# Graph attention with residual and norm: two early adjacency groups, three batches of scores ahead

## The diff under test

- The early groups are two instead of three, so each of the eight early loads of adj has 128 KB instead of 192 KB.
- Three batches are scored in the head (`HEAD = 3`). Behind eight of its nine bursts runs an adjacency piece: a whole group (24 steps of two matmuls) or half of one, as `LATER_ADJ` lists.
- `probs` has three buffers. The third lies over `x_nodes` and the raw later adj, which now has one buffer for each of the six groups; the exponentials of batch 2 wait for the split of the group in their place. The rows of x for the residual are loaded again, batch by batch (`x_own`), from a further input `x_rows`.
- The loop has no scores beside its last two aggregations; in the last of them the mix of the batch before stands behind the first aggregation piece.
- The first burst no longer waits for a copy of `ax` out of a score buffer.

```diff
-EARLY_ADJ = 3
+EARLY_ADJ = 2
-HEAD = 2
+HEAD = 3
+LATER_ADJ = ((2, 0, 24), (3, 0, 24), (4, 0, 12), (4, 12, 24), (5, 0, 24), (6, 0, 12), (6, 12, 24), (7, 0, 24))
...
+            x_nodes = load_tile("x_nodes", [P, NCH, B * C])
+            load_tile("unused", [P, HEAD * NCH * N - 3 * EARLY - NCH * B * C - LATER * NCH * P])
+            adj_raw = load_tile("adj_raw", [P, LATER, NCH * P])
+        probs = sb("probs", [P, HEAD, NCH, N])
...
             def load_adj(group):
                 n = group - EARLY_ADJ
-                if n >= RAW_ADJ:
-
-                    sp.wait_ge(adj_split, n - RAW_ADJ + 1)
-                sp.dma_start(adj_raw[:, n % RAW_ADJ, :], adjT[n]).then_inc(adj_landed[n % RAW_ADJ], 16)
+                sp.dma_start(adj_raw[:, n, :], adjT[n]).then_inc(adj_landed[n], 16)
+
+            def load_x_own(b):
+                if b < 2:
+
+                    sp.wait_ge(ax_ready, NCH)
+                else:
+
+                    sp.wait_ge(residual_added, b - 1)
+                sp.dma_start(x_own[:, b % 2, :, :], x_rows[b]).then_inc(x_own_landed[b % 2], 16)
...
+            load_adj(2)
+            load_x(1)
             load_adj(3)
             load_adj(4)
-            load_x(1)
             load_adj(5)
             double_k(0)
             load_adj(6)
...
                     pe.wait_ge(qk_split, batch * HALVES + HALVES)
-                if j == 1 and batch == 0:
-
-                    pe.wait_ge(ax_copied, 1)
-                elif j == 3 and batch + 1 < B:
+                if j == 3 and batch + 1 < B:
...
-            def adj_times_x(group):
-
-                pe.wait_ge(ax_copied, group)
+            def adj_times_x(group, first, end):
...
+                products = [(a, k, right) for k in range(NCH) for right in (xn_high, xn_low)]
+                products += [(b, k, xn_high) for k in range(NCH)]
+                if first == 0:
+
+                    pe.wait_ge(ax_copied, group)
+                    pe.wait_ge(adj_rounded, n + 1)
+                for at in range(first, end):
+                    left, k, right = products[at]
+                    if at == 2 * NCH:
+                        pe.wait_ge(adj_split, n + 1)
                     for h in range(HALVES):
...
-            group = EARLY_ADJ
             for b in range(HEAD):
                 for i in range(BURSTS):
                     score_burst(b, i)
-                    if group < NCH:
-                        adj_times_x(group)
-                        group += 1
+                    if b * BURSTS + i < len(LATER_ADJ):
+                        adj_times_x(*LATER_ADJ[b * BURSTS + i])

             for b in range(LAST):
-                if b > 0:
+
+                scored = b + HEAD <= B
+                if b > 0 and scored:
                     mix_batch(b - 1)
                 for i in range(BURSTS):
                     aggregate(b, i)
+                    if i == 0 and not scored:
+                        mix_batch(b - 1)
                     if b + HEAD < B:
                         score_burst(b + HEAD, i)
...
+                elif batch == HEAD - 1 and j >= EARLY_ADJ:
+
+                    act.wait_ge(adj_split, j - EARLY_ADJ + 1)
```

More of the change, by code:

```diff
@@ L22 @@
 SCORE_BUFS = 3
-RAW_ADJ = 4
 ADJ_BUFS = 2
-EARLY_ADJ = 3
+EARLY_ADJ = 2
 PIECE = EARLY_ADJ * P
@@ L45, in bits, with gnn_resnorm_kernel @@
     return ap.bitcast(F32)
-def gnn_resnorm_kernel(nc: bass.Bass, xT, xn, adj_early, adjT, w_all, out):
+def gnn_resnorm_kernel(nc: bass.Bass, xT, xn, x_rows, adj_early, adjT, w_all, out):
     ctx = ExitStack()
@@ L79, in gnn_resnorm_kernel @@
         k_low = sb("k_low", [P, 2, BANK], F32R)
-        x_nodes = sb("x_nodes", [P, NCH, B * C])
         xn_high = sb("xn_high", [P, NCH, B * C], F32R)
         xn_low = sb("xn_low", [P, NCH, B * C], F32R)
-        adj_raw = sb("adj_raw", [P, RAW_ADJ, NCH * P])
-        adj_high = sb("adj_high", [P, ADJ_BUFS, NCH * P], F32R)
-        adj_low = sb("adj_low", [P, ADJ_BUFS, NCH * P], F32R)
         ax = sb("ax", [P, NCH, B * C])
         ax_scaled = sb("ax_scaled", [P, 2, NCH, C])
-        neg_max = sb("neg_max", [P, 2, NCH])
-        sums = sb("sums", [P, 2, NCH])
+        neg_max = sb("neg_max", [P, HEAD, NCH])
+        sums = sb("sums", [P, HEAD, NCH])
         recip = sb("recip", [P, 2, NCH])
[L95 to L99, removed]
         stats = sb("stats", [P, NCH, 6])
@@ L109, in gnn_resnorm_kernel, with load_tile @@
         idle_mark = sb("idle_mark", [P, 2])
[L112 to L116, removed]
+        LATER = NCH - EARLY_ADJ
+        with ExitStack() as loads:
+            def load_tile(name, shape, dt=F32):
+                return loads.enter_context(nc.sbuf_tensor(name, shape, dt))
+            early_raw = load_tile("early_raw", [P, EARLY])
+            early_high = load_tile("early_high", [P, EARLY], F32R)
+            early_low = load_tile("early_low", [P, EARLY], F32R)
+            x_nodes = load_tile("x_nodes", [P, NCH, B * C])
+            load_tile("unused", [P, HEAD * NCH * N - 3 * EARLY - NCH * B * C - LATER * NCH * P])
+            adj_raw = load_tile("adj_raw", [P, LATER, NCH * P])
+        probs = sb("probs", [P, HEAD, NCH, N])
+        with ExitStack() as parts:
+            adj_high, adj_low = [
+                parts.enter_context(nc.sbuf_tensor(name, [P, ADJ_BUFS, NCH * P], F32R))
+                for name in ("adj_high", "adj_low")]
+        x_own = sb("x_own", [P, 2, NCH, C])
+        agg = sb("agg", [P, BANK])
+        y = sb("y", [P, NCH, C])
+        cent = sb("cent", [P, NCH, C])
+        normed = sb("normed", [P, NCH, C])
         scores = [pb(f"scores{i}", [P, HALVES, BANK]) for i in range(SCORE_BUFS)]
         acc = pb("acc", [P, 2, BANK])
-        early_into = (acc[:, 0, :], acc[:, 1, :], scores[2][:, 0, :])
+        early_into = (acc[:, 0, :], acc[:, 1, :])
         last_into = (acc[:, LAST % 2, :], scores[1][:, 0, :])
@@ L130, in gnn_resnorm_kernel @@
         early_adj_landed = [sem(f"early_adj_landed{i}") for i in range(NCH)]
-        adj_landed = [sem(f"adj_landed{i}") for i in range(RAW_ADJ)]
+        adj_landed = [sem(f"adj_landed{i}") for i in range(LATER)]
+        x_own_landed = [sem(f"x_own_landed{i}") for i in range(2)]
         k_doubled = [sem(f"k_doubled{i}") for i in range(2)]
@@ L260, in _ @@
             double_k(2)
+            load_x(4)
+            double_k(3)
+            load_x_own(0)
             for b in range(LAST):
@@ L263, in _ @@
                     load_x(b + HEAD + 2)
+                load_x_own(b + 1)
                 if b + HEAD + 1 < B:
@@ L361, in early_adj_times_x @@
                         project(0)
-            def adj_times_x(group):
-                pe.wait_ge(ax_copied, group)
+            def adj_times_x(group, first, end):
                 n = group - EARLY_ADJ
                 a, b = adj_high[:, n % ADJ_BUFS, :], adj_low[:, n % ADJ_BUFS, :]
-                def products(left, k, right, start=False, stop=False):
+                products = [(a, k, right) for k in range(NCH) for right in (xn_high, xn_low)]
[7 more added lines that the diff above has]
+                        pe.wait_ge(adj_split, n + 1)
                     for h in range(HALVES):
                         last = nc.tensor.matmul(acc[:, h, :], left[rows(h), k * P:(k + 1) * P], right[rows(h), k, :],
[L373 to L383, removed]
+                                                start=(at == 0), stop=(at == len(products) - 1))
+                if end == len(products):
+                    last.then_inc(ax_ready, 1)
             def aggregate(b, i):
@@ L395, in aggregate @@
                         last = nc.tensor.matmul(acc[rows(h), b % 2, :], ax_scaled[:, b % 2, j, :],
-                                                probs[:, b % 2, j, h * BANK:(h + 1) * BANK],
+                                                probs[:, b % HEAD, j, h * BANK:(h + 1) * BANK],
                                                 start=(j == 0), stop=(j == NCH - 1))
@@ L405, in aggregate_last @@
                         last = nc.tensor.matmul(into[rows(h), 0:HALF_BANK], ax_scaled[:, LAST % 2, j, :],
-                                                probs[:, LAST % 2, j, at:at + HALF_BANK],
+                                                probs[:, LAST % HEAD, j, at:at + HALF_BANK],
                                                 start=(j == 0), stop=(j == NCH - 1))
@@ L471, in round_adj @@
                 n = group - EARLY_ADJ
-                act.wait_ge(adj_landed[n % RAW_ADJ], 16 * (n // RAW_ADJ + 1))
+                act.wait_ge(adj_landed[n], 16)
                 if n >= ADJ_BUFS:
                     act.wait_ge(ax_ready, group - ADJ_BUFS + 1)
-                nc.scalar.activation(adj_high[:, n % ADJ_BUFS, :], adj_raw[:, n % RAW_ADJ, :],
-                                     ACT.Copy).then_inc(adj_rounded, 1)
+                nc.scalar.activation(adj_high[:, n % ADJ_BUFS, :], adj_raw[:, n, :], ACT.Copy).then_inc(adj_rounded, 1)
             def round_qk(batch, h):
@@ L486, in exp @@
```

(41 more changed lines are left out.)

## The computation

```python
# x: (8, 1024, 64) float32, adj: (1024, 1024) float32, W*: (64, 64), b*: (64,)
Q = einsum('bnc,oc->bno', x, Wq) + bq
K = einsum('bnc,oc->bno', x, Wk) + bk
V = einsum('bnc,oc->bno', x, Wv)
score = softmax(einsum('bnc,bmc->bnm', Q, K), axis=1)
score = einsum('bnm,mc->bnc', score, adj)     # (b, 1024, 1024) times adj
out = layernorm(x + einsum('bnm,bmc->bnc', score, V), axis=-1, eps=1e-5)
```

## The kernel as it stood

| | |
|---|---|
| time, median of 3 runs (lowest to highest) | 177.44 us (177.17 to 177.59) |
| profiled execution, its own time / its span | 177.23 us / 175.4 us |
| TensorE (PE) busy | 168.6 us, 96% |
| VectorE (DVE) / ScalarE (ACT) / GpSimd (POOL) busy | 128.2 / 104.3 / 71.7 us |
| chain that ended last, by engine | PE 88%, DVE 4%, DMA 3%, ACT 2% |
| chain by line, the largest | L395 aggregation 27%, L325 scores 26%, L372 later adj groups 16%, L338 early adj groups 6% and 3% |
| k_low<-qk_low, median from issue to landing | 2.3 us |

### Profiler output for the unedited kernel

How to read it: one execution, slowest core, us unless ns; L and a number is a source line. 1 busy time by engine, 2 the same in 40 slices (tenths; PEclk the granted TensorE clock), 3 DMA queues, 4 the chain that set the end, 5 groups by cost and what they waited for, 6 DMA issues and landing times.

```text
span 175.4 us, 3104 instructions
## 1 busy us (share of the span) xinstructions
PE 168.6 (96%) x1176; PEld 110.9 (63%) x1176; DVE 128.2 (73%) x259; ACT 104.3 (59%) x179; POOL 71.7 (41%) x65
## 2 busy tenths in 40 slices
PE   7999999999999999999999999999999999999980
PEld 7686879999999964456445556544545635444740
DVE  1349547739385487766998799699789968993564
ACT  4567607467570739477768658678865865771230
POOL 0679990455092004020419216342800820649170
PEclk9999999999999999999999999999999999999998
DMA  5999690700006000510140350323015010010102
GB/s 155 291 392 403 189 312 27 179 4 0 0 6 179 0 0 4 129 52 0 27 96 0 120 120 4 112 62 68 0 65 120 0 65 0 0 60 0 64 25 94
DMA packets 8190, 15.01 MB, mean 86 GB/s; under 512 B 1136, under 2 KB 2544, under 8 KB 8176
## 3 DMA queue, kind: packets, MB, share of 16 engines
q1 hardware_dynamic: 8176, 14.82, 28.0%
HBM read 8.52 MB, written 2.10 MB: 61 GB/s over the span
## 4 chain that ended last, share of the span: by engine, by line
PE 88%; DVE 4%; DMA 3%; ACT 2%; SPq 1%; issue 0%; DVEq 0%
PE acc L395 27%; PE scores L325 26%; PE acc L372 16%; PE acc L338 6%; PE acc L421 4%; PE scores L338 3%; PE scores L287 3%; DMA x_nodes<-xn 3%; ACT probs L493 2%; PE acc L405 2%; PE scores L405 1%; DVE stats L670 1%; DVE ax L571 1%; DVE neg_max L576 1%; DVE y L684 0%; SPq L220 0%
## 5 line engine op out<-in xcount | busy, mean ns | idle before, releaser
L493 ACT ACTIVATE probs<-scores,neg_max 128x1024 f32<-128x1024 f32 x64 | 71.5, 1117 | 43.8 <-DVE neg_max L576 43.8
L576 DVE TENSOR_REDUCE neg_max<-scores 128x1 f32<-128x1024 f32 x64 | 75.0, 1215 | 11.6 <-PE scores L325 11.6
L395 PE MATMUL acc<-probs,ax_scaled 128*64 128x512 f32 x224 | 51.9, 598 | 0.0
L395 PEld LDWEIGHTS acc<-probs,ax_scaled 128*64 128x64 f32 x224 | 14.7, 136 | 25.8 <-issue 25.5
L725 POOL TENSOR_TENSOR ax_scaled<-ax,recip 128x512 f32<-128x512 f32 (+2 forms) x8 | 7.5, 938 | 52.0 <-DVE recip L593 42.2
L325 PE MATMUL scores<-qk_high,k_high 64*128 64x512 f32 x64 | 27.1, 424 | 0.1
L325 PE MATMUL scores<-qk_high 64*128 64x512 f32 x64 | 27.1, 424 | 0.0
L325 PE MATMUL scores<-qk_high,k_low 64*128 64x512 f32 x64 | 24.9, 389 | 0.0
L325 PE MATMUL scores<-qk_low,qk_high 64*128 64x512 f32 x64 | 24.9, 389 | 0.0
L325 PE MATMUL scores<-qk_high,qk_low 64*128 64x512 f32 x64 | 24.9, 389 | 0.0
L325 PE MATMUL scores<-qk_low,k_high 64*128 64x512 f32 x64 | 24.9, 389 | 0.0
(11 more groups left out here) (76 smaller groups left out, 267.1 us busy)
## 6 DMA issues: line engine op xcount, KB each, us to landing
adj_raw<-adjT SPq DMA_DIRECT2D x5, 512.0 KB, 6.8
x_nodes<-xn SPq DMA_DIRECT2D x8, 256.0 KB, 5.8
x_half<-xT SPq DMA_DIRECT2D x8, 256.0 KB, 3.0
k_high<-qk_high SPq DMA_DIRECT2D x16, 128.0 KB, 2.3
k_low<-qk_low SPq DMA_DIRECT2D x16, 128.0 KB, 2.3
out<-normed SPq DMA_DIRECT2D x7, 256.0 KB, 2.0
early_raw<-adj_early SPq DMA_DIRECT2D x8, 192.0 KB, 5.6
out<-y SPq DMA_DIRECT2D x2, 128.0 KB, 1.7
```

The lines of the kernel that those rows point to most:

```text
L395: last = nc.tensor.matmul(acc[rows(h), b % 2, :], ax_scaled[:, b % 2, j, :], probs[:, b % 2, j, h * BANK:(h + 1) * BANK], start=(j == 0), ...
L493: nc.scalar.activation(probs[:, par, j, :], buffer_of(j)[:, :, :].rearrange("p h m -> p (h m)"), ACT.Exp, bias=neg_max[:, par, j:j + 1], a ...
L576: nc.vector.tensor_reduce(neg_max[:, batch % 2, j:j + 1], buffer_of(j)[:, :, :].rearrange("p h m -> p (h m)"), AX_X, ALU.max, negate=True) ...
```

## Expected

The prediction took TensorE, with 88% of the chain, to bound the kernel. Its terms, -1.1 us gain, +2.5 us wait and +0.2 us division, summed to +1.6 us in the span; it predicted 178.7 us, range 176.9 to 180.2 us.

## Measured

Change in run time: +2.5%.

The changed kernel took 181.96 us (median of 6 runs, 180.41 to 182.9) against 177.31 us for the kernel before: ratio 1.025, 95% interval 1.0223 to 1.0278. It is slower by 4.65 us. The profiled execution took 182.33 us, with a span of 180.5 us where the kernel before had 175.4 us.

What follows compares the result with a forecast made beforehand.

Steps and rivals of the forecast that it cites:

- the price of the start: Before the first score burst: TensorE, its early products ending 5.5 us earlier, waits for the doubled K, about +2.5 us.
- K's landing: At the start: K's low halves land 2.3 us after issue; K comes forward only 2 us, to about 21.1 us.
- the gain: Batch 2's scores move from loop to head, -0.7 us; their aggregation runs unbroken, -0.4 us; together -1.1 us.
- the length of the wait: Before the first scores: TensorE stands about 2.5 us, from early products' end at 18.6 us to K at 21.1 us.
- the last division: At the end: the last batch's division, later by one aggregation piece, may cost 0.2 us.
- The rival: Three-early-groups test: head order, half groups, third buffer or added loads cost the time, 180 us or more; no chance given.
- enough room: In the head: half groups leave VectorE and ScalarE enough room; no cost was set for it.
- The forecast's way to a faster kernel: At the start: x's split, freed of GpSimd's larger splits, ends by 14.5 us, K lands by 19 us: 176.6 us; faster 0.25.

## Afterwards

### Why the direction was right and the size was not

The forecast was slower by 1.4 us, 178.7 us with a range up to 180.2 us. The kernel lost 4.65 us (ratio 1.025, interval 1.0223 to 1.0278). The step that failed is the price of the start: TensorE's wait for K, the projected input that the first scores need in both halves of the partitions, was put at 2.5 us, with a landing time that did not hold and nothing for the clock. The first later group began at 26.14 us, where 26.42 us less the 5.5 us of the moved group would be 20.9 us: the start cost 5.2 us, 1.3 us more by K's landing and 1.4 us more by the clock.

**Main cause.** An adjacency group, 5.6 us of TensorE work, was moved from ahead of the arrival of K to behind it, and the first score, which waits for K, came only 1.7 us earlier (at 22.43 us, before at 24.16 us). TensorE stood for 2.4 us, and then ran the first burst at half clock, 3.71 us for 2.26 us. With three early groups put back and all else of the change kept, the kernel took 177.90 us, 4.06 us less than the changed one. With the moved group run ahead of the first scores it took 179.31 us, 2.65 us less.

**Right: that TensorE would stand for K, and the gain.** The forecast said that TensorE would stand ahead of the first scores for K; it stood for 2.4 us. It gave the scoring of a third batch in the head -1.1 us; three bursts cost 6.3 us there and 7.3 us left the loop, -1.0 us. That whole gain is there, and too small.

**Right by luck: the length of the wait.** It was to be about 2.5 us, from the end of the early products at 18.6 us to K at 21.1 us. Both came later, at 20.04 and 22.43 us, and the two errors cancel in the length. With two groups a chunk, TensorE outran the loads of x and its split into high and low parts, and stood several times in the early stage (1.98 us of the 15.43 us from 4.61 to 20.04 us). That alone cost nothing, as K was later still.

**Mis-sized: K's landing, +1.3 us.** The forecast brought the issue of K's low half forward by 2 us, and in the profiled execution it came forward by that, from 20.28 to 18.28 us. For the landing it then took the 2.3 us of the profile of the kernel before. (Its sum for the kernel before, 20.28 us with 1.24 us of issue and 2.3 us, is 23.8 us and not 23.2 us; but the landing counts from the second DMA's issue at 20.9 us, which does give 23.2 us.) In the kernel before these DMAs met a queue that had run dry (DMA share 0.16 from 18.7 to 19.5 us). The changed kernel issues as much adj ahead of K, four loads of 512 KB and eight of 128 KB for three of 512 KB and eight of 192 KB, 3,072 KB either way, and K 2 us earlier: its DMAs stood behind these loads, with the DMA engines busy all of the time (share 1.03 from 16 to 20 us, before 0.81), and took 3.0 to 3.6 us. In two more kernels with the same order of loads they took 3.2 to 3.8 and 2.7 to 4.2 us. With K's DMAs issued ahead of two adj loads they landed in 2.2 to 2.4 us, the first score started at 20.37 us, and the kernel took 179.39 us, 2.57 us less: the landing, the clock that a shorter wait of 1.12 us left alone, and in the profiled execution an issue that came 0.8 us earlier. The Trainium skill, "DMA: Bandwidth & Descriptors", section "Queues, rings and completion order", says that each DMA engine takes the descriptors of a ring in order; the trace agrees, with a median of 3.3 us behind the loads and 2.3 us ahead of them, though bandwidth shared with them would show the same.

**Missing: the clock, +1.4 us.** The wait was priced as a wait only. While TensorE stood from 20.04 us its granted clock went from 1.00 to 0.50, and it was 1.00 again only from 25.5 us. With nine matmuls of no use put into the wait the clock stayed at 1.00, the first burst took 2.35 us, and the kernel took 180.77 us, 1.2 us less, with intervals that overlap a little. The Trainium skill, "TensorE: Matmul & The Clock Gate", "Part 1: The HAM clock gate", says that the array is clocked at half rate unless its recent activity releases the gate; the trace agrees, with 0.50 behind the wait.

**Missing: the tiles' new places, +0.85 us.** With the third buffer for the exponentials over x and adj, the operands of the later groups have other places in SBUF. Six groups took 5.60 us each and not 5.45 us. The kernel before with nothing but its tiles moved to these places took 177.96 us, 0.69 us more, with 5.60 us in each of its five groups.

**Not there: the last division.** 0.2 us were set aside for the division of the last batch, which comes one aggregation piece later; TensorE ran through.

The sum with these terms: 1.6 forecast for the span, + 1.3 + 1.4 + 0.85 - 0.2 is 4.95 us; the profiled spans differ by 5.1 us. (The forecast's 178.7 us lies 0.3 us below its own sum, as 1.6 us on the 177.44 us that it started from is 179.0 us.)

**The rival.** That the head's order, the half groups or the added loads cost the time is ruled out as the main cause by the kernel with three early groups put back: it kept three batches in the head, half groups in another order and the added loads, and was slower than the kernel before by 0.4% only. In the head of the changed kernel TensorE has no gap from 26.14 to 74.17 us. The half groups left enough room there, as forecast, but their order matters: in the order with three early groups two stops of TensorE for the split of the next batch's projection cost 0.9 us. The forecast's way to a faster kernel, K by 19 us, did not come about. Even with K's DMAs moved ahead, the scores started at 20.37 us and the split of x for the next batch held them up until 21.81 us.

Open: the times of the changed kernel spread over 2.5 us and those of the kernel before over 0.6 us. Two things were seen to vary. In one execution with two early groups the clock fell in the early stage as well, and K's low half was issued at 18.28, 18.32 and 17.53 us in three profiled executions with the same work ahead of it. The mean granted clock does not account for the spread: it was 0.989 in the fastest execution (180.41 us) and in the slowest (182.9 us). What accounts for it is not shown.

### What to carry to other kernels

Work that is moved across a fixed arrival saves nothing ahead of it: find what the next stage waits for, and ask how far that moves, before counting the work as moved evenly. If it moves less, add to the wait what the slow clock costs after it (1.4 us here), or put useful work in it. And a landing time read where the queue was empty does not hold for the same DMA issued earlier, behind large loads (2.3 us, and then 3.0 to 3.6 us).

### What the runs showed of the hardware beyond what was expected

- Behind a stand of 2.4 us the granted clock was 0.50; behind stands of 1.12 and 0.47 us, with K's DMAs moved ahead, it was 1.00.
- The place of tiles in SBUF changed TensorE's pace: 24 pairs of 64-row matmuls of 512 columns took 5.45 us in one set of places and 5.60 us in another, with the same instructions in the same order.
